# Attention: the values of two steps together in every even step, the sums behind them

**Profiler page.** The page is one execution under the profiler, slowest core; times in us unless marked ns, Lnnn a source line. Parts: engine busy times, 40 slices in busy tenths (PEclk is TensorE's granted clock), DMA queues, the critical chain, the costliest instruction groups (busy, mean ns, idle before and its releaser), DMA issues. The chain is left out here.

```text
span 3565.6 us, 50576 instructions
## 1 busy us (share of the span) xinstructions
PE 3347.2 (94%) x18588; PEld 1944.4 (55%) x18588; DVE 2086.2 (59%) x4451; ACT 1651.5 (46%) x3086; POOL 2116.2 (59%) x1523
## 2 busy tenths in 40 slices
PE   6999997999999999999999999999999899969775
PEld 5888885544444444444444444444443688844332
DVE  3223225766666666666666666666663456645554
ACT  2111110565555655565565556556566112217653
POOL 2444342566676666766766766766677455524775
PEclk9999996999999999999999999999999899989887
DMA  4443435010110110110110110110200443422221
GB/s 150 132 140 118 136 108 154 25 49 25 49 49 25 49 49 25 49 49 26 49 49 25 52 45 25 58 40 25 58 19 19 144 146 130 137 110 80 95 95 71
DMA packets 157783, 256.60 MB, mean 72 GB/s; under 512 B 45824, under 2 KB 54272, under 8 KB 155744
## 3 DMA queue, kind: packets, MB, share of 16 engines
q1 hardware_dynamic: 145888, 215.61, 19.6%
q0 software_dynamic: 11648, 37.76, 3.2%
HBM read 153.70 MB, written 98.57 MB: 71 GB/s over the span
## 5 line engine op out<-in xcount | busy, mean ns | idle before, releaser
L579 ACT ACTIVATE probs<-ps_s 128x512 f32<-128x512 f32 (+3 forms) x2560 | 1211.8, 541 | 793.5 <-PE ps_s L729 685.7
L638 POOL TENSOR_TENSOR pairs<-probs 128x1024 f32<-128x1024 f32 (+2 forms) x640 | 1228.7, 1940 | 499.0 <-ACT probs L579 499.0
L665 DVE TENSOR_REDUCE part_max<-ps_m 128x1 f32<-128x512 f32 x1536 | 971.7, 684 | 345.5 <-PE ps_m L719 343.6
L729 PE MATMUL ps_s<-q_st,k_st 98*128 98x512 f32 (+3 forms) x2560 | 992.8, 400 | 7.9 <-ACT probs L579 6.2
L719 PE MATMUL ps_m<-k_st,q_st 96*128 96x512 f32 (+3 forms) x2560 | 958.8, 397 | 38.3 <-DMA ident<-identity 21.8
L729 PEld LDWEIGHTS ps_s<-q_st,k_st 98*128 98x128 f32 x2560 | 480.6, 189 | 562.0 <-ACT probs L579 264.4
L661 DVE CUSTOM_DVE_ANT_0 scratch<-ps_m,causal 128x128 f32<-128x128 f32 (+3 forms) x1024 | 463.5, 487 | 300.4 <-PE ps_m L719 292.1
L719 PEld LDWEIGHTS ps_m<-k_st,q_st 96*128 96x128 f32 x2560 | 489.6, 193 | 243.7 <-DVE part_max L665 130.7
L740 PE MATMUL ps_o<-probs,v_st 128*32 128x512 f32 (+3 forms) x5120 | 600.9, 541 | 0.5 <-POOL probs L622 0.5
L751 PE MATMUL ps_l<-pairs,ones 128*32 128x512 f32 (+1 forms) x2560 | 306.4, 550 | 0.9 <-POOL pairs L638 0.9
L251 DVE SCALAR_TENSOR_TENSOR prod<-ps_qk,bqk,trig 128x512 f32<-128x512 f32 x160 | 109.1, 745 | 294.4 <-POOL halves L217 161.9
(11 more groups left out here) (97 smaller groups left out, 3335.5 us busy)
## 6 DMA issues: line engine op xcount, KB each, us to landing
qk_halves<-halves SPq DMA_DIRECT2D x160, 256.0 KB
q_st<-qk_halves SPq DMA_DIRECT2D x64, 512.0 KB, 4.7
x_in<-x_chunks SPq DMA_DIRECT2D x8, 2048.0 KB, 12.0
q_st<-qk_halves SPq DMA_DIRECT2D x64, 256.0 KB, 3.4
att_o<-o_sb SPq DMA_DIRECT2D x64, 256.0 KB, 2.4
x<-z SPq DMA_DIRECT2D x32, 512.0 KB, 5.6
x<-x SPq DMA_DIRECT2D x32, 512.0 KB, 6.9
att<-att_o SPq DMA_DIRECT2D x7, 2048.0 KB, 8.3
```

The lines of the kernel that those rows point to most:

```text
L579: act.activation(probs[:, x % RING, j, off:CH], ps_s[:, n % SB, off:CH], ACT.Exp, scale=HD ** -0.5).then_inc(exp_done, 1)
L638: pool.tensor_tensor(pairs[:, x // 2 % 2, heads, off:CH], probs[:, (x - 1) % RING, heads, off:CH], probs[:, x % RING, heads, off:CH], ALU. ...
L665: dve.tensor_reduce(part_max[:, j, t, g:g + 1], ps_m[:, bank, 0:w], AX.X, ALU.max).then_inc(m_used, 1)
L729: pe.matmul(ps_s[:, n % SB, off:CH], k_st[0:ROWS + 2, p % 2, kt * P:(kt + 1) * P], q_st[0:ROWS + 2, c, j, off:CH], start=True, stop=True). ...
```

**Timings so far.**

| | before |
|---|---|
| median of 3 runs | 3563.59 us (3563.58 to 3564.04) |
| the profiled execution: its time / its span | 3567.31 us / 3565.6 us |
| TensorE busy (share of the span) | 3347.2 us (94%) |
| VectorE busy | 2086.2 us (59%) |
| GpSimd busy | 2116.2 us (59%) |
| ScalarE busy | 1651.5 us (46%) |
| mean granted TensorE clock | 0.966 |

**Task.**

```python
scores = jnp.einsum('bhqd,bhkd->bhqk', q, k) / math.sqrt(HEAD_DIM)
causal = jnp.tril(jnp.ones((seq_len, seq_len), dtype=bool))
scores = jnp.where(causal[None, None, :, :], scores, jnp.float32(-1e+20))
attn = jax.nn.softmax(scores, axis=-1)
out = jnp.einsum('bhqk,bhkd->bhqd', attn, v)
```

**Change tried.** Before, step x does `values(x - 2)`, and an even x also `pair_sums(x - 3)` behind it. After, an odd step has scores and maxima only, and an even step x does `values(x - 2)`, `values(x - 1)` and `pair_sums(x - 3)`, in this order. The other engines' lists stay as they are, and so do the maxima dealt to each step.

```diff
@@ -775,8 +775,10 @@
                     for n in ns[done:upto]:
                         unit(n)
                     done = upto
-                if 0 <= x - LAG < TOTAL:
-                    values(x - LAG)
+                if x % 2 == 0:
+                    for y in (x - 2, x - 1):
+                        if 0 <= y < TOTAL:
+                            values(y)
                 if x - SUM_LAG + 1 > 0 and (x - SUM_LAG + 1) % 2 == 1:
                     pair_sums(x - SUM_LAG + 1)
```

**Outcome.** The edit cost 0.98% of the run time.

The changed kernel takes 3600.88 us (median of 4 runs, 3597.33 to 3603.64) against 3563.82 us before (3563.58 to 3565.33): 37 us more, ratio 1.0098 with a 95% interval of 1.0083 to 1.0113. It is slower, as forecast, and inside the range of 3530 to 3625 us, but by 37 us and not by 16.

The account below looks back on a forecast made before the run. TensorE's instruction order and number were taken as the bound: 90 us of change-overs saved less 112 us of new waits for VectorE gives some 20 us slower, 3583 us; predicted 3580 us, range 3530 to 3625.

Parts of the forecast that it names:

- the side: Whole kernel: forecast slower, 3580 us; chances 0.55 slower, 0.15 within 0.2%, 0.30 faster.
- the clock was taken as full: Stretch of attention: TensorE read as running at the full granted clock, with no term for a drop.
- one change-over less in a pair: TensorE, each pair of steps: one block of values in place of two removes 0.28 us of change-overs.
- 90 us for all 320 pairs: TensorE's path: 320 x 0.28 = 90 us of change-overs removed, with no work added.
- the wait for the banks, 112 us: TensorE waiting for VectorE to free three maximum banks: mean 0.35 us a pair, 112 us over 320 pairs.
- some eight: Maxima arriving at VectorE in one unbroken stretch of 3.8 us, into three banks; each takes 0.6 us to reduce.
- 0.55 us near narrow scores: Phases with narrow diagonal scores: TensorE reaches the last maximum sooner, wait 0.55 us in a fifth of the pairs.
- "a few" us: ScalarE's copy of the output, now between exponentials with no block beside it, can add a few us more.
- The sum: Whole kernel: 90 - 112 = -22, some 20 us slower, 3583 us; the prediction then states 3580.
- TensorE is busy in 396.14 of 400 us: Stretch of attention: the order and number of TensorE's instructions were taken as the bound.
- VectorE at 69%: Stretch of attention: VectorE busy 275.13 of 400 us, so taken as not the bound before the change.

**Why the prediction was right on the side and wrong on the size.**

**The main cause.** The changed kernel is 37 us slower because it collects the scores and maxima of two steps in one unbroken run. The values block between them was the time in which VectorE, which reduces the maxima out of three PSUM banks, caught up. Where maxima come in a burst, TensorE now waits for VectorE more than is saved by going into a block of values and back once in two steps and not twice. And behind the dearest burst its granted clock fell to the lower level (1.2 GHz) for a few us in seven of the fourteen groups between the first and the last, which is 11 of the 34.5 us by which the two traces differ. That the bursts are the cause of both is shown by two pairs of runs. With the old order put back in only 4 of the 20 pairs of steps of a group (those around the bursts of maxima) the kernel took 3567.5 us against 3600.9, ratio 1.0006 (0.9997 to 1.0016) to the kernel before. And with VectorE reducing half of each tile the changed kernel was faster than the kernel before with the same cut, 3441.6 against 3473.2 us; the same four pairs, 2.18 us a group longer with whole tiles, were 0.40 us shorter. In neither of these two kernels did the clock fall in the fourteen groups any more. Some 5 us of the loss lie in the last 20 steps, which have no maxima: their cause is not shown.

Below, a stretch is the time from one block of values and sums to the next: two steps, 20 stretches in a group of 40 steps.

**The step that failed: the clock was taken as full, at no cost.** The prediction read "the full granted clock" from a window of 400 us of the kernel before and had no term for it. In the groups in which the clock did stay full the changed kernel is 1.13 us longer, 18 us for sixteen groups, which is the size that was forecast. The stretch behind the dearest burst took 6.00 us where the clock was full (6.13 before) and 7.24 to 7.83 where it was 0.78 to 0.82 on the mean: 11 us over fourteen groups. The last 20 steps, which have no maxima at all, took 66.9 us in place of 61.6, at a mean clock of 0.92 in place of 0.97; some 3.5 of these 5 us are the clock by an estimate from the two windows. Together that is 17 us on top of the 18. What made the clock fall in one group and not in the next stays open.

**Right in kind: one change-over less in a pair gives time.** The prediction took 0.28 us for going into a block of values and back to scores, from the starts of neighbouring matmuls. With VectorE's work halved and ScalarE's copy of the output moved away from between two runs of exponentials, the stretches with full-width scores and no copy are 0.28 us shorter on the mean. The Trainium skill ("TensorEngine Tiling (Array Packing)", "Key Properties") says that a change of tiling mode drains TensorE; a values matmul has weights of 128 x 32 in one of four column groups and a score 98 x 128, and by that rule a price at each change is what one expects. The trace agrees that there is one, 0.28 us for both ways together; that it is the drain no run here shows.

**Wrong in size: 90 us for all 320 pairs.** The price holds for wide scores only. With both waits lowered the whole gain was 3473.2 - 3413.9 = 59 us, 0.19 us in a pair: stretches that begin with 128-column scores gave 0.10 to 0.17 us, and those around the burst between a gain of 0.10 and a loss of 0.07, though there VectorE still had part of the say with half the work. The last 20 steps took 5 of the missing us, again with the clock at 0.92 in place of 0.97.

**Right in mechanism, wrong in place and size: the wait for the banks, 112 us.** The prediction reckoned that the eighth maximum of a run can only start once the fifth is reduced, and TensorE does take VectorE's pace at the end of the run: maxima 0.60 us apart in place of 0.47. But it spread the maxima evenly, "some eight", with 0.3 us in an ordinary pair and 0.55 us near narrow scores. They are dealt by load, 5 to 13 to a pair. Taking a gain of 0.28 us for each, and only groups with the full clock, three stretches with bursts or a transpose of the maxima gave back 0.93, 0.56 and 0.83 us, and of the thirteen others without a copy nine gave back 0.05 to 0.18 and four 0.37 to 0.42. In the dearest stretch it is four wide maxima followed by narrow ones: TensorE comes to a narrow one at once and gets its bank 0.61 us behind the one before.

**Passed over too lightly: ScalarE.** The prediction said that the copy of the output, now between exponentials with no block beside it, can add "a few" us. It is 17 us with whole maxima (3600.9 to 3583.6 with the copy moved, where the clock fell in more groups; 22 by the groups with the full clock) and 28 with halved ones (3441.6 to 3413.9), some 0.4 to 0.5 us in each of three or four stretches of a group. Before the change a block of values parted the exponentials of the step with the copy from those of the next; now scores follow at once and find three banks full.

**The sum.** The forecast was 90 us saved against 112 of waits for VectorE, 22 slower (3586 us), though it stated 3583 and then 3580, 16 us above the kernel before. By the runs it is 59 saved against 94.5 given back: 67 to 77 to VectorE and 28 to 17 to the copy, as one or the other is taken away first (halving VectorE's work took 92.5 us from the kernel before, 159 from the changed kernel and 170 from the changed kernel with the copy moved). The cost of the lower clock is inside these figures. They split the 35 us between the changed kernel and the kernel before (3565.7 in these runs) and do not test the split, as all are differences of the same times. Gain and wait were both put too high by 31 and 35 to 45 us, which nearly cancels: that the forecast comes close to the 18 us found at the full clock is in part luck.

**A step that failed unseen: "TensorE is busy in 396.14 of 400 us", so VectorE at 69% was taken for an engine with room.** The kernel before had at least 92 us of waits for VectorE in it: with VectorE's work halved it took 3473.2 us in place of 3565.7, and in 400 us 2525 matmuls passed in 399.28 us of busy time, against 2424 in 396.14. A matmul's record of 0.40 us covers a wait of up to 0.16 us ahead of the next start. The Trainium skill ("Perfetto Trace Analysis", "Identifying the Most-Contended Engine") calls matmul busy time a bad measure of how close a kernel is to its limit, because matmuls are pipelined, and points to the work done against the peak and to the busy share of the weight loads. Here that share agrees in part: 196.21 us of 400 became 205.72 with VectorE's work halved. It does not tell the changed kernel, 1.0% slower, from the kernel before: 196.64 against 196.21.

**What to carry to other kernels.**

Putting like work together on the engine that sets the end saves change-overs, but it also turns a steady supply to the engines behind it into bursts, and their banks must hold the burst, not the mean. So count what arrives in each unbroken run against the banks and the pace of its reader, stretch by stretch; the mean busy share (69% here) says nothing about it, and a change that loses on the whole can gain in places: 8 of the 20 stretches became 0.10 to 0.22 us shorter here. Look at the granted clock stretch by stretch too: here it fell behind the waits, and a mean over 400 us rounded that to 1.00. Read the pace of TensorE from the distance of its starts, and move small work of the other engines, such as the copy here, into the new long gap. With the old order kept in the four stretches around the bursts and the copy moved, the kernel took 3543.6 us, 21 us less than the kernel before.

**What was not expected of the hardware.**

- In the changed kernel the same order of work, with waits for VectorE of some 0.3 us in it, was followed by a mean granted clock of 0.78 to 0.82 over the next 7.2 to 7.8 us in seven groups and by the full clock in seven others. Where it fell, the clock was the larger price: 1.6 us a group, against 1.1 for everything else.
- A TensorE that shows 99% busy was a good 4% off its own pace in attention: 132.79 us for a group of 40 steps, and 127.36 with VectorE's work halved.
- TensorE's matmuls of 128 columns start 0.06 us apart when banks are free (1401.02 for a maximum, 1401.08 for the score behind it, in the trace after) and 0.61 us apart in the burst. VectorE's reductions of 128 columns start 0.23 us apart (2054.68, 2054.91 in that trace), so even for narrow tiles the reader sets the pace once the banks are full.
